# Prologue of a fused attention and expert kernel: zero products, reordered GpSimd work, one normalisation on ScalarE

**Trace summary.** The page is one execution under the profiler, slowest core; times in us unless marked ns, Lnnn a source line. Parts: engine busy times, 40 slices in busy tenths (PEclk is TensorE's granted clock), DMA queues, the critical chain, the costliest instruction groups (busy, mean ns, idle before and its releaser), DMA issues.

```text
span 374.5 us, 6138 instructions
## 1 busy us (share of the span) xinstructions
PE 342.2 (91%) x2181; PEld 156.7 (42%) x2181; DVE 297.8 (80%) x715; ACT 242.4 (65%) x306; POOL 11.4 (3%) x30
## 2 busy tenths in 40 slices
PE   1888899999999999989999899999999999999995
PEld 1653233223223333224455445555445554545552
DVE  5987986787774785886999997799995986859774
ACT  1589998999989999995272453624437263463631
POOL 8400000000000000000000000000000000000000
PEclk9999999999999999999999999999999999999999
DMA  5940170002011032088202251030133510301000
GB/s 146 312 119 6 41 256 3 0 19 54 0 38 35 2 52 37 4 205 103 15 8 112 38 109 53 3 112 1 42 49 70 178 45 3 112 0 30 1 0 28
DMA packets 54429, 22.82 MB, mean 61 GB/s; under 512 B 40128, under 2 KB 50032, under 8 KB 54144
## 3 DMA queue, kind: packets, MB, share of 16 engines
q1 hardware_dynamic: 54400, 22.44, 25.0%
HBM read 13.16 MB, written 1.11 MB: 38 GB/s over the span
## 4 chain that ended last, share of the span: by engine, by line
PE 65%; ACT 14%; DVE 14%; issue 6%; DMA 1%; DVEq 0%; ACTq 0%
PE ps L815 16%; PE ps L689 12%; PE ps L843 11%; ACT P L916 7%; PE ps L676 5%; PE ps L631 3%; PE ps L775 3%; PE ps L704 2%; DVE P L1303 2%; ACT L944 2%; DVE P L1312 2%; PE ps L663 2%; ACT P L944 1%; PE ps L758 1%; PE ps L756 1%
## 5 line engine op out<-in xcount | busy, mean ns | idle before, releaser
L916 ACT ACTIVATE P<-ps 128x1024 f32<-128x1024 f32 x144 | 134.7, 1043 | 7.6 <-PE ps L676 7.4
L944 ACT ACTIVATE P<-ps,gub 128x512 f32<-128x512 f32 x64 | 43.2, 686 | 60.3 <-PE ps L815 59.2
L689 PE MATMUL ps<-P,v 128*32 128x512 f32 x576 | 76.3, 604 | 0.4 <-DVE oT L1273 0.2
L843 PE MATMUL ps<-P,dnT 128*128 128x512 f32 x128 | 65.5, 595 | 0.0
L1303 DVE TENSOR_SCALAR P<-ps,gub 128x512 f32<-128x512 f32 x64 | 47.7, 746 | 12.1 <-PE ps L815 12.1
L815 PE MATMUL ps<-xh,guh 128*128 128x512 f16 x128 | 48.7, 381 | 6.0 <-ACT P L944 4.4
L1312 DVE SCALAR_TENSOR_TENSOR P<-P,wb 128x512 f32<-128x512 f32 x64 | 43.7, 683 | 6.3 <-ACT P L944 6.1
L815 PE MATMUL ps<-xl,guh 128*128 128x512 f16 x128 | 48.5, 379 | 0.0
L815 PE MATMUL ps<-xh,gul 128*128 128x512 f16 x128 | 48.5, 379 | 0.0
L1315 DVE SCALAR_TENSOR_TENSOR P<-P 128x512 f32<-128x512 f32 x64 | 44.3, 692 | 2.2
L676 PE MATMUL ps<-qkT 32*128 32x512 f16 x288 | 28.5, 383 | 7.2 <-ACT P L916 7.1
(11 more groups left out here) (157 smaller groups left out, 414.8 us busy)
## 6 DMA issues: line engine op xcount, KB each, us to landing
wb<-combine_rows SPq DMA_DIRECT2D x8, 1024.0 KB, 5.9
P<-_L_ffn_gate_up_proj_dram SPq DMA_DIRECT2D x4, 512.0 KB, 6.6
vb<-kz SPq DMA_DIRECT2D x2, 1024.0 KB, 5.6
xs<-in_L_attn_hidden_dram SPq DMA_DIRECT2D x4, 256.0 KB, 3.9
P<-in_L_ffn_down_proj_dram SPq DMA_DIRECT2D x1, 1024.0 KB
qkT<-stk SPq DMA_TRANSPOSE x32, 2.5
kz<-qkT SPq DMA_DIRECT2D x16, 32.0 KB, 2.0
vb<-v SPq DMA_DIRECT2D x32, 9.0 KB, 1.9
```

Source lines behind the costliest of these rows:

```text
L689: last = nc.tensor.matmul(OB[32 * c:32 * c + 32, :], v[:, b, kt, c, :], P[:, u % 4, c * 512:(c + 1) * 512], start=first, stop=u in ENDS)
L843: nc.tensor.matmul(Y, dnT[:, r, :], up[:, m % 4, :], start=False, stop=r == E * IT - 1).then_inc(s_dn, 1)
L916: nc.scalar.activation(P[:, u % 4, part * 1024:(part + 1) * 1024], PAIR[(2 * u + part) % 3], ACT.Exp, scale=EXP_SCALE).then_inc(s_ex, 1)
L944: nc.scalar.activation(act_in[:, n % 4, :], RING[(2 * n) % 3], ACT.Silu, scale=ALPHA / ACC, bias=gub[:, e, i:i + 1]).then_inc(s_gs, 1)
```

**Starting point.**

- time, median of 3: 376.44 us
- profiled execution: 376.39 us, span 374.5 us
- TensorE busy: 342.2 us (91%)
- VectorE busy: 297.8 us (80%)
- ScalarE busy: 242.4 us (65%)
- GpSimd busy: 11.4 us (3%)
- granted TensorE clock in all stretches of the first 35 us: 1.00
- second batch's `v` clear on GpSimd (10.32 us): 1.03 us
- first evacuation of the projection starts on VectorE: 12.88 us
- the square on ScalarE, which waits for the last evacuation, starts: 14.54 us
- projection of the second half batch (28.89 us), 4 products: 0.92 us
- the projection weights' scaling for the local stage (27.16 us): 0.28 us
- ScalarE, 128x1024 from PSUM / 128x512 from PSUM, mean: 1043 ns / 597 ns

**Reference program.**

```python
x = L0_attn_hidden                    # (2, 1024, 128) float32
xn = _layernorm(x, axis=-1)
s = attn(xn)                          # two attentions, each with a residual:
    # x = x + global_latent_attn(rmsnorm(x, norm1_w), ...)   causal, 16 heads of 8, 4 k/v heads
    # x = x + local_gqa_attn(rmsnorm(x, norm2_w), ...)       causal, window of 32
g = _silu(ffn(xn))                    # 8 experts of 256, the best 4 weighted by a softmax
out = x + s * g
```

**Change tried.** TensorE multiplies the cleared `kz` block with itself: 14 products of 512 columns as soon as the first clear is done, 4 behind the first two transposes, 2 behind the first weight product. Nothing reads their results. GpSimd builds the local mask ahead of the second batch's clears, and these wait for the fourth weight step (`s_pe_` at 4) and no longer for the first normalised rows. The second half batch is normalised by ScalarE as `x * r + (-mean * r)`; VectorE computes the shift `-mean * r`.

```diff
+            def zero_products(count):
+
+                for _ in range(count):
+                    nc.tensor.matmul(RING[2], kz[:, 0, 0, :], kz[:, 0, 1:5, :], start=True, stop=True)
+
+            pe.wait_ge(s_zero, 1)
+            zero_products(14)
             pe.wait_ge(s_prep, 8 * 16)
             nc.tensor.transpose(SIDE[0:32, 0:128], kvd[:, :], ident).then_inc(s_pw, 1)
             nc.tensor.transpose(SIDE[:, 192:192 + E], rw_in[:, :], ident[0:E, 0:E]).then_inc(s_pw, 1)
 
+            zero_products(4)
+
             def first_weights():
                 pe.wait_ge(s_pe_, 2)
                 nc.tensor.matmul(SIDE[:, 128:192], kvdT[:, :], kvu[:, :], start=True, stop=True).then_inc(s_pw, 1)
+                zero_products(2)
...
+                if k == "norm" and qh == 1:
+                    act.wait_ge(s_shift, 1)
+                    for i in range(HT):
+                        last = nc.scalar.activation(x[:, b, HT + i, :], xs[:, b, HT + i, :], ACT.Identity, scale=rs[:, 1, 0, i:i + 1], bias=mv[:, i, 1:2])
+                    last.then_inc(s_xn, 1)
...
-            pool.wait_ge(s_xn, 1)
-            nc.gpsimd.memset(kz[:, 1, :, :].bitcast(fp32), 0.0).then_inc(s_zero, 1)
-            link(nc.gpsimd.memset(v[:, 1, :, :, :], 0.0))
-            nc.gpsimd.memset(v[:, 1, :, :, HD:HD + 1], 1.0).then_inc(s_zero, 1)
...
+            band_mask()
+            pool.wait_ge(s_pe_, 4)
+            nc.gpsimd.memset(kz[:, 1, :, :].bitcast(fp32), 0.0).then_inc(s_zero, 1)
+            link(nc.gpsimd.memset(v[:, 1, :, :, :], 0.0))
+            nc.gpsimd.memset(v[:, 1, :, :, HD:HD + 1], 1.0).then_inc(s_zero, 1)
+
             def global_step(u):
-                if u == BANDED:
-                    band_mask()
+                pass
...
+                if k == "std" and qh == 1:
+                    nc.vector.scalar_tensor_tensor(mv[:, :, 1], mv[:, :, 0], -1.0, rs[:, 1, 0, :], ALU.mult, ALU.mult).then_inc(s_shift, 1)
-                if k == "norm" and ph == "g":
+                if k == "norm" and ph == "g" and qh != 1:
```

More of the change, by code:

```diff
@@ L377, in gated_attention_moe_kernel @@
         s_xn = sem("normed")
+        s_shift = sem("mean_scaled")
         s_xtp = sem("x_transposed")
```

**Outcome.** The kernel needs nearly the same time, 0.35% more.

The changed kernel takes 377.70 us (median of 7 runs, 377.45 to 377.97), the kernel before 376.41 us in the same runs (376.23 to 376.52). The ratio is 1.0035 with a 95% interval of 1.0024 to 1.0047: slower by 1.29 us, outside the range that was forecast.

What follows compares the result with a forecast made beforehand. A serial path through projection and VectorE evacuations, then nearly gapless ScalarE, bounds the first 27 us; later ScalarE, VectorE and TensorE alternate. Front +0.1 and normalisation +0.3 give +0.4 us at most: predicted 376.7 us, range 375.4 to 377.4.

Steps and rivals of the forecast that it cites:

- the price of that normalisation: Second half batch's normalisation on ScalarE: four times 0.26 us, ending near 27.2 us, first exponential follows it, +0.3 us.
- the front: Projection to last evacuation: two small VectorE operations held until 12.3 and 13.3 us, evacuations end 14.6 not 14.5, net +0.1 us.
- The room: On ScalarE before the first attention exponential: from the shift ready at 26.15 us to the exponential's earlier start at 26.84.
- The gain of TensorE: Projection on a warm TensorE: products end near 12.0 us instead of 13.8, offering 1.1 us, eaten by held VectorE operations.
- the strongest other side: Small operations not held, evacuations end 0.8 us sooner, normalisation +0.2 us: 375.8 us, or 375.3 with overlap; no separate chance.
- the way to the end: After the first attention exponential: a delay or gain there reaches the kernel's end at about its own size.

**Why the prediction was wrong.**

**The main cause of the slower kernel is the normalisation on ScalarE.** Put alone into the kernel before it made it 377.56 us against 376.35, ratio 1.0034, where the whole change has 1.0035. By the profiled spans it is 1.0 us of the 1.2. It acts twice. First, ScalarE can't start it before VectorE's shift at 26.2 us, works 1.65 us on it, and only then takes the first attention exponential, which was due at 26.84 us: the four activations stand in 26.29 to 27.94, the exponential starts at 27.83, 0.99 us late, and 0.9 of it stays on the chain to 240 us. Second, in all four kernels with these activations ScalarE stands still 0.32 us at about 241 us, and in all four without them 0.04 us at the same place: 0.28 us more. Together 1.2 us, the difference of the spans. That this second part comes from ScalarE's longer stream of instructions is only a guess; no run changed the stream's length alone, so its mechanism stays open.

**The step that failed is the price of that normalisation.** The forecast took four times 0.26 us, from ScalarE's long operations scaled down to 128 columns, had it end near 27.2 us and booked +0.3 us. The operation took 0.50 us each, with starts 0.38 us apart, so 1.65 us for the four and not 1.0. The shift was forecast for 26.15 us and was ready at 26.20. With 1.65 us in place of 1.0 the forecast's own sum gives 26.15 + 1.65 = 27.80 us for the first exponential, +0.96, and with its +0.1 of the front, from 376.44, 377.5 us, already above the range's 377.4. The stop of 0.28 us, which the forecast didn't have at all, makes it 377.8; measured were 377.70.

The scaled rows had constants as scale and bias; here both are read per partition from memory. The profile of the kernel before had a pair that shows such a price (columns: busy us, mean ns, idle before):

```profile
L944 ACT ACTIVATE P<-ps,gub 128x512 f32<-128x512 f32 x64 | 43.2, 686 | 60.3 <-PE ps L815 59.2
L927 ACT ACTIVATE P<-ps 128x512 f32<-128x512 f32 x32 | 17.4, 595 | 6.1 <-PE ps L758 6.1
```

The first reads its bias (`gub`) from memory and takes 91 ns more than the second, of the same columns. Two operands at that price on top of 0.26 us are an estimate of 0.44 us, most of the way to 0.50. No run changed the operands alone, so that they are the reason is argued and not shown. By the Trainium skill ("ScalarE: Activation LUTs", What ACT_TABLE_LOAD costs) each pointer operand adds about 93 ns and back-to-back activations overlap by about as much; for 128 columns and two pointers an estimate from its figures is 0.48 us. The trace's 0.50 agrees, with an overlap of 0.12 us.

**The room was counted rightly, and it was small.** ScalarE was idle 1.01 us before the first exponential, but the forecast counted only from the ready shift, 0.69 us. It was 0.68 us with the normalisation alone (start at 26.16) and 0.55 in the changed kernel (26.29). The move bought nothing either: the transposes that wait for the normalised rows started at 28.00 us instead of 27.39, and VectorE, which did the work in 1.12 us beside the score products, then stood idle 1.96 us.

**The front of the prologue came as forecast.** The projection ended at 11.91 us (12.0 forecast), the two small statistics that were forecast to be held by GpSimd's clears were held until 12.49 and 13.40 us (12.3 and 13.3), the first evacuation started at 13.44 (13.4) and the square at 14.62, net +0.08 us (+0.1). The gain of TensorE was lost there: with the clears put behind the evacuations, 10 zero products in TensorE's idle gap and the normalisation on VectorE, the square started at 13.57 us, and the kernel took 375.27 us, 0.28% under the kernel before. So the strongest other side that the forecast named, that the statistics are not held and the evacuations end 0.8 us sooner, was real, and was closed by the place of the clears. The Trainium skill ("Advanced Engine Details and Errata", Mode Summary) says that VectorE's second memory port is shared with GpSimd and that two-port instructions and GpSimd's block each other; the trace agrees, with 1.09 us beside a clear and 0.17 us without. Not every operation is held: beside the same two clears a RECIPROCAL took 0.18 us and an element-wise product 0.16 us, and the two that were held are both TENSOR_SCALAR. Whether these are the page's two-port instructions no run here shows.

**One thing that the forecast didn't have did happen, and cost nothing.** The early end of TensorE's work left it idle for 3.2 us, after which its granted clock was at the lower level until about 20.1 us, and the expert weights' preparation was 0.6 us late (its last evacuations started at 24.36 us, 23.76 before). With the gap filled by 13 products the clock stayed at 1.00 and the scores came 0.58 us sooner, but the exponential moved by 0.01 us, since the normalisation still ended at the same time. Only with the normalisation on VectorE does the clock show: first exponential at 27.61 us with the fall, 27.02 without, and 376.93 against 376.65 us. The intervals of those two overlap, so this last price rests on the traces. That the gap is the reason is shown, since the 13 products are all that was changed when the clock stayed up. The Trainium skill ("TensorE: Matmul & The Clock Gate", HAM oscillation — how this bites in real kernels) tells of waits that let the clock fall back between bursts of products. This gap did too, though the first 0.7 us of work behind it still ran at 1.00.

**What was said of the way to the end was right.** The forecast had a delay of the first exponential reach the end at about its own size. Of the 0.99 us, 0.9 stood at 34, 112 and 240 us, in a chain that was otherwise the same; and in the kernel with the clears behind the evacuations the exponential was 0.99 us sooner and the span 1.0 us shorter (373.5 against 374.5).

**What to carry to other kernels.**

Before moving work into an engine's idle time, count the room from the moment at which the work's input is ready to the next thing that the engine owes, and price the work from a row with the same kinds of operands, not only the same columns. The forecast did the first and not the second. When one engine of a chain gets faster, look at what then meets what: here a clear met the statistics, and an idle gap met the clock. Repair two suspected losses together as well as apart, since side by side each hides the other.

**What the runs showed of the hardware that was not expected.**

- An activation of 128 x 128 float32 with scale and bias per partition took 0.50 us (0.496 to 0.512), starts 0.38 us apart.
- A TENSOR_SCALAR of VectorE on 4 columns took 1.09 us beside a GpSimd clear of 128 x 2048, ended when the clear did, and took 0.17 us away from it. A RECIPROCAL on 4 columns beside a clear of 128 x 1024 took 0.18 us.
- TensorE started at 2.66 us on 512-column products at one every 0.43 us, and was at full speed from about 6.5 us, one every 0.22 us; the clock record shows 1.00 for both, so at the start it doesn't tell the lower level. Idle from 12.8 to 16.0 us, it was granted 0.50 of its clock from about 16.7 to 20.1 us (by the half-microsecond stretches), although it was busy nearly all of that time.
- Four activations more in the first 30 us went with 0.28 us more standstill of ScalarE at 241 us, in four kernels of four; in the four without them the longer stop was absent.
